# Writing 0.01 z + x back into PSUM, and adding PSUM to the rectified rows half by half

## The diff under test

VectorE writes 0.01 z + x in place into `ps_z` (or `ps_n` for edges), no longer into the SBUF tile that holds x. The addition to `yo` (or `nat`) then reads PSUM. For dense rows it is done per half, right after that half's `dense_c1`, no longer once per pair at the tail. TensorE's next write to the same PSUM bank waits for the addition (d_y, e_y), no longer for the step before it (d_u, e_u); counts of d_y are doubled.

```diff
--- before.py
+++ after.py
@@ -311,7 +311,7 @@
                     sp.wait_ge(d_1, 2 * (q - XR) + 2)
                 sp.dma_start(xtb[0:D, k, :], xt[q]).then_inc(l_xt[k], 16)
                 if q >= XR:
-                    sp.wait_ge(d_y, q - XR + 1)
+                    sp.wait_ge(d_y, 2 * (q - XR) + 2)
                 if q < NQ - 1:
                     sp.dma_start(xn[:, k, :], x_q[q]).then_inc(l_xn[k], 16)
                 else:
@@ -422,7 +422,7 @@
                     return
                 pe.wait_ge(d_c1, 2 * q + h + 1)
                 if q >= 1:
-                    pe.wait_ge(d_u, 2 * (q - 1) + h + 1)
+                    pe.wait_ge(d_y, 2 * (q - 1) + h + 1)
                 for j in range(HJ):
                     last = nc.tensor.matmul(ps_z[:, h, row(j)], c1t[:, q % 2, cols(h * HJ + j)], wr2[:, :],
                                             start=True, stop=True)
@@ -468,7 +468,7 @@
                 pe.wait_ge(b_c1d, c + 1)
                 pe.wait_ge(b_scan, c + 1)
                 if c >= 1:
-                    pe.wait_ge(e_u, c)
+                    pe.wait_ge(e_y, c)
                 else:
                     pe.wait_ge(a_nc, NCH)
                 for r in range(TPC):
@@ -717,8 +717,8 @@
                 dve.wait_ge(d_r, 2 * q + h + 1)
                 if h == 0:
                     dve.wait_ge(l_xn[k], 16 * (q // XR) + 16)
-                t = xn[:, k, halfrow(h)]
-                V.scalar_tensor_tensor(out=t, in0=ps_z[:, h, 0:HJ * D], scalar=SLOPE, in1=t,
+                t = ps_z[:, h, 0:HJ * D]
+                V.scalar_tensor_tensor(out=t, in0=t, scalar=SLOPE, in1=xn[:, k, halfrow(h)],
                                        op0=ALU.mult, op1=ALU.add).then_inc(d_u, 1)
 
             def dense_c1(q, h):
@@ -728,17 +728,17 @@
                 t = c1t[0:D, q % 2, half(h)]
                 V.tensor_tensor(t, ps_1[0:D, h, :], t, ALU.max).then_inc(d_c1, 1)
 
-            def dense_y(q):
-                if not real(q):
-                    return
-                dve.wait_ge(d_u, 2 * q + 2)
-                t = yo[:, q % YR, :]
-                V.tensor_tensor(t, t, xn[:, q % XR, :], ALU.add).then_inc(d_y, 1)
+            def dense_y(q, h):
+                if not real(q):
+                    return
+                dve.wait_ge(d_u, 2 * q + h + 1)
+                t = yo[:, q % YR, halfrow(h)]
+                V.tensor_tensor(t, ps_z[:, h, 0:HJ * D], t, ALU.add).then_inc(d_y, 1)
 
             def dense_stats(q):
                 if not real(q):
                     return
-                dve.wait_ge(d_y, q + 1)
+                dve.wait_ge(d_y, 2 * q + 2)
                 if q >= 2:
                     dve.wait_ge(d_std, q - 1)
                     dve.wait_ge(d_shift, q - 1)
@@ -767,15 +767,16 @@
                     dense_shift(d - 2)
                     dense_u(d - 1, 0)
                     dense_c1(d, 0)
+                    dense_y(d - 1, 0)
 
             def dense_mid(steps):
                 for d in steps:
                     dense_u(d - 1, 1)
                     dense_c1(d, 1)
+                    dense_y(d - 1, 1)
 
             def dense_tail(steps):
                 for d in steps:
-                    dense_y(d - 1)
                     dense_stats(d - 1)
                     dense_norm(d - 2)
 
@@ -810,12 +811,12 @@
             def edge_y(c):
                 dve.wait_ge(b_nc, c + 1)
                 dve.wait_ge(l_dst[c % RD], 64 * (c // RD) + 64)
-                u = g_dst[:, c % RD, :]
-                V.scalar_tensor_tensor(out=u, in0=ps_n[:, 0:TPC * D], scalar=SLOPE, in1=u,
+                u = ps_n[:, 0:TPC * D]
+                V.scalar_tensor_tensor(out=u, in0=u, scalar=SLOPE, in1=g_dst[:, c % RD, :],
                                        op0=ALU.mult, op1=ALU.add).then_inc(e_u, 1)
                 dve.wait_ge(e_u, c + 1)
                 t = nat[:, c * TPC:(c + 1) * TPC, :]
-                V.tensor_tensor(t, t, u.rearrange("p (r d) -> p r d", r=TPC), ALU.add).then_inc(e_y, 1)
+                V.tensor_tensor(t, u.rearrange("p (r d) -> p r d", r=TPC), t, ALU.add).then_inc(e_y, 1)
 
             def edge_stats(c):
                 dve.wait_ge(e_y, c + 1)
```

## What the kernel has to compute

```python
def _egnn_conv(x, src, dst, edge_attr, W_msg, W_edge, W_root, b):
    msg = x[src] @ W_msg + edge_attr @ W_edge
    agg = segment_max(msg, dst, num_segments=x.shape[0])
    agg = where(isneginf(agg), 0.0, agg)
    return agg + x @ W_root + b
c1 = leaky_relu(_egnn_conv(x, src, dst, edge_attr, W1_msg, W1_edge, W1_root, b1))
c2 = leaky_relu(_egnn_conv(c1, src, dst, edge_attr, W2_msg, W2_edge, W2_root, b2))
out = layernorm(x + c2)      # over 96 features, eps 1e-5
```

## The kernel as it stood

| | before |
|---|---|
| time, median of 3 | 1302.89 us |
| the profiled execution's time / its span | 1300.07 / 1297.9 us |
| busy: PE, DVE, ACT, POOL | 1025.2, 811.4, 691.7, 986.8 us |
| mean granted TensorE clock | 0.733 |
| L239 gather g_src<-in_x (x196), POOL | 188.9 us, mean 964 ns |
| L249 scatter agg_table<-nat (x196), POOL | 203.9 us, mean 1040 ns |
| L239 gather g_src<-agg_table (x196), POOL | 193.7 us, mean 988 ns |
| L239 gather g_dst<-in_x (x196), POOL | 194.4 us, mean 992 ns |
| L249 scatter out<-nat (x196), POOL | 205.1 us, mean 1047 ns |
| L721 DVE xn<-ps_z,xn 128x384 (x196) | 108.9 us, mean 556 ns |
| L736 DVE yo<-yo,xn 128x768 (x98) | 92.6 us, mean 945 ns |
| L814 DVE g_dst<-ps_n,g_dst 128x384 (x49) | 27.3 us, mean 557 ns |
| L818 DVE nat<-nat,g_dst 128x384 (x49) | 27.3 us, mean 558 ns |
| L798 DVE xe<-rt 96x512 (x49) | 33.7 us, mean 688 ns |

### One profiled run, no edit

How to read it: one execution, slowest core, us unless ns; L and a number is a source line. 1 busy time by engine, 2 the same in 40 slices (tenths; PEclk the granted TensorE clock), 3 DMA queues, 4 the chain that set the end, 5 groups by cost and what they waited for, 6 DMA issues and landing times.

```text
span 1297.9 us, 16475 instructions
## 1 busy us (share of the span) xinstructions
PE 1025.2 (79%) x4312; PEld 683.9 (53%) x4312; DVE 811.4 (63%) x1763; ACT 691.7 (53%) x1685; POOL 986.8 (76%) x986
## 2 busy tenths in 40 slices
PE   3677566768999999568888788888888889999910
PEld 1333333335666666346666556666566666666610
DVE  4223233326777777548778777787877787777720
ACT  1323234435666666425666666666666677666620
POOL 7777777777777777777777777777777778777775
PEclk9878688886555555578888888888988886555555
DMA  7999889856767777725555555555555536777520
GB/s 221 310 323 312 281 289 325 266 122 192 215 207 210 211 218 219 227 81 161 160 163 159 156 155 156 158 167 163 171 155 156 159 110 183 216 218 210 164 72 29
DMA packets 106083, 248.88 MB, mean 192 GB/s; under 512 B 26656, under 2 KB 27552, under 8 KB 105992
## 3 DMA queue, kind: packets, MB, share of 16 engines
q1 hardware_dynamic: 67432, 161.21, 41.4%
q0 software_dynamic: 31360, 48.23, 15.1%
q10 hardware_dynamic: 7200, 38.40, 7.8%
HBM read 141.94 MB, written 105.80 MB: 191 GB/s over the span
## 4 chain that ended last, share of the span: by engine, by line
POOL 28%; PE 28%; issue 16%; ACT 14%; DVE 7%; DMA 5%; DVEq 0%; ACTq 0%; POOLq 0%; SPq 0%
POOL agg_table L249 12%; POOL g_src L239 12%; ACT yo L567 7%; PE ps L417 7%; PE ps_z L427 7%; PE ps_n L475 3%; PE ps_t L403 3%; PE ps_m L407 3%; PE ps_n L476 3%; DMA agg_table<-nat,end_i 3%; ACT nat L629 2%; POOL g_dst L239 2%; POOL out L249 2%; DVE yo L736 2%; DVE stat L747 2%
## 5 line engine op out<-in xcount | busy, mean ns | idle before, releaser
L427 PEld LDWEIGHTS ps_z<-wr,c1t 97*128 97x128 f32 x1568 | 304.7, 277 | 132.7 <-issue 90.4
L417 PE MATMUL ps<-xtb,wr 97*96 97x512 f32 x392 | 303.4, 868 | 0.0
L427 PE MATMUL ps_z<-wr,c1t 97*128 97x96 f32 x1568 | 300.0, 357 | 3.9 <-DVE c1t L729 3.9
L249 POOL DMA_INDIRECT out<-nat,end_i x196 | 205.1, 1047 | 59.8 <-issue 51.8
L249 POOL DMA_INDIRECT agg_table<-nat,end_i x196 | 203.9, 1040 | 59.8 <-issue 55.2
L567 ACT ACTIVATE yo<-yo,shift,rstd 128x96 f32<-128x96 f32 x654 | 243.8, 457 | 0.5 <-DVE shift L710 0.5
L239 POOL DMA_INDIRECT g_src<-agg_table,src_i x196 | 193.7, 988 | 60.9 <-issue 56.1
L239 POOL DMA_INDIRECT g_dst<-in_x,own_i x196 | 194.4, 992 | 59.7 <-issue 59.7
L239 POOL DMA_INDIRECT g_src<-in_x,src_i x196 | 188.9, 964 | 60.9 <-issue 58.5
L694 DVE TENSOR_TENSOR_SCAN mx<-mask,mx,ps_m 96x512 f32<-96x512 f32 x96 | 122.1, 1272 | 158.5 <-PE ps_m L407 158.4
L729 DVE TENSOR_TENSOR c1t<-ps,c1t 96x512 f32<-96x512 f32 x196 | 134.3, 685 | 76.6 <-ACT c1t L541 76.6
(11 more groups left out here) (58 smaller groups left out, 1195.9 us busy)
## 6 DMA issues: line engine op xcount, KB each, us to landing
xtb<-in_xt SPq DMA_DIRECT2D x98, 384.0 KB, 4.6
agg_table<-zero ACTq DMA_DIRECT2D x50, 750.0 KB
xn<-in_x SPq DMA_DIRECT2D x97, 384.0 KB, 3.3
out<-yo SPq DMA_DIRECT2D x97, 384.0 KB, 3.8
mask<-mask_row SPq DMA_DIRECT2D x98, 192.0 KB, 5.2
root_keep<-rt SPq DMA_DIRECT2D x49, 192.0 KB, 4.9
rt<-root_keep SPq DMA_DIRECT2D x49, 192.0 KB, 4.7
xe<-in_eat SPq DMA_DIRECT2D x98, 64.0 KB, 4.9
```

The lines of the kernel that those rows point to most:

```text
L249: nc.gpsimd.indirect_dma_start(out=rows, out_offset=bass.IndirectOffsetOnAxis(ap=end_i[:, t:t + 1], axis=0), in_=nat[:, t, :], in_offset=N ...
L417: nc.tensor.matmul(ps_1[0:D, h, :], wr1[:, :], xtb[:, k, half(h)], start=True, stop=True).then_inc(d_1, 1)
L427: last = nc.tensor.matmul(ps_z[:, h, row(j)], c1t[:, q % 2, cols(h * HJ + j)], wr2[:, :], start=True, stop=True)
```

## On the chip

Run time went down by 3.5%.

| | before | after |
|---|---|---|
| time, median of 8 runs | 1301.49 us (1299.77 to 1303.89) | 1256.72 us (1255.57 to 1257.14) |
| span of the profiled run | 1297.9 us | 1254.1 us |
| busy PE / DVE / ACT / POOL | 1025.2 / 811.4 / 691.7 / 986.8 us | 1011.8 / 815.1 / 693.7 / 937.7 us |

The ratio is 0.9653, 95% interval 0.9642 to 0.9664: faster by 44.8 us. GpSimd's busy time fell by 49.1 us; VectorE's rose by 3.7.

A forecast was written before the change was run, and what follows sets the result against it. GpSimd's back-to-back indirect DMAs were taken as the bound; shorter table scatters (14 us), output scatters (12), second-layer gathers (7) and first stage (2) sum to 35 us, giving 1268 us, 8 times in 10 within 1254 to 1289.

The forecast's parts named there:

- GpSimd bounds this kernel.: Every busy stage: GpSimd issues indirect DMAs back to back, 0.30 us between them, a plain one 0.96 us, so 1.26 each.
- One long scatter per dense pair, 6.71 us apart, because of the addition.: Scatters: one starting 0.42 us into VectorE's addition of two SBUF tiles takes 1.36 us for 0.96, once per dense pair.
- The table scatters get 14 us shorter and the first stage 2.: Table stage: 35 pairs at 0.4 us give 14 us, of 16 us above plain scatters; first stage gives 2.
- The output scatters are 17 us above plain ones: Output stage: scatters of 1047 ns against 960, 17 us, of which 12 us are counted as gain.
- The second-layer gathers are 18 us above plain ones: Second-layer stage: gathers of 988 and 992 ns against about 944; 12 us without the leaky relu's third, 7 counted.
- The 0.56 us per chunk that the half in front of the edge scale might have cost: Second-layer stage: first half addition precedes the edge scale ScalarE awaits; the rival charges 33 chunks, 18 us.
- TensorE's new wait loses little.: Dense pairs: TensorE's new wait for the addition ends near its issue, with little lost; no size given.
- The rival, 1321 us: Long scatters have another cause and stay, edge-scale delay adds 18 us; no own chance, slower by over 0.2% got 0.06.

## Review

### Why the prediction was right

The forecast was 1268 us, 1254 to 1289; measured were 1256.7, near the low end. The direction and the mechanism held, and the gain was 44.8 us where 35 were summed.

The main cause: in this kernel GpSimd issues 980 indirect DMAs one after another, and VectorE's additions of two SBUF tiles lengthened the DMA issues that they met: all 98 additions of the dense rows lengthened one, and 30 issues were lengthened under an addition of the edges. Reading one operand from PSUM ended that. The number that shows it: with 0.01 z + x written to and read from SBUF again, and halves, order and waits left as changed, the kernel took 1288.9 us and not 1256.7, while the addition itself took 0.545 us against 0.544. A useless addition put into each pair of the changed kernel shows the same for the read alone: from PSUM it cost 2 us, from SBUF 10.6.

- *"GpSimd bounds this kernel."* Right. Its busy time fell by 49.1 us and the span by 43.8; of the rest, 4 us went into a longer wait for the last table scatters to land (6.5 us between the last table scatter's start and the first gather's, 2.5 before; why they landed later is not shown). With 40 us more work on VectorE from PSUM the time rose by 2 us only.
- *One long scatter per dense pair, 6.71 us apart, because of the addition.* Right. Each of the 98 dense additions lengthened one DMA, by 46.9 us in all, and the longest durations of both scatter groups went from 2.2 and 2.36 us to 1.04 and 1.47. The Trainium skill, page "SBUF — State Buffer", section "SBUF: two separate sides", says that VectorE and GpSimd share one pair of SBUF ports by an exclusive lock, which an operation with two SBUF inputs takes against a GpSimd instruction that reads SBUF, and that whichever starts first has it for its whole instruction. The trace agrees with the first part (1.36 us of scatter under such an addition, 0.96 under one that reads PSUM) and not with the second: a scatter that had begun 0.53 us before the addition was held up by 1.35 us all the same. That the DMA issue reads SBUF is not shown by a run here.
- *The table scatters get 14 us shorter and the first stage 2.* Right: from the first table scatter to the last it was 15.4 us less, and the first stage ended 3.4 us earlier.
- *The output scatters are 17 us above plain ones, "of which I count 12, since some of their longest durations don't look like this pattern".* This term was undersized: the stage got 16.1 us shorter. The long ones were the same pattern met at another moment. At 1092.72 us a scatter took 2.31 us; the dense addition had begun 0.53 us into it, not before it, and there too the scatter was over 0.84 us after the addition's end.

```profile
1092.72 2.31 POOL L249 DMA_INDIRECT out<-nat,end_i  x1 [0.30 <-issue]
...
1093.25 0.94 DVE L736 TENSOR_TENSOR yo<-yo,xn 128x768 f32<-128x768 f32 x1
```

- *The second-layer gathers are 18 us above plain ones; a third of that belongs to the leaky relu and stays, and of the other 12 us only 7 count, since computing is nearly as slow.* This was undersized twice. The leaky relu's share was 1.9 us and not 6 (4.2 us in the changed kernel), and computing kept up: from the first gather to the first output scatter the stage took 454.8 us for 467.7, 12.9 less (8.9 with the longer wait ahead of it). The 0.56 us per chunk that the half in front of the edge scale might have cost did not show.
- *TensorE's new wait loses little.* Right: eight waits for the addition, 7.2 us in all, and GpSimd waited in none of them. It is right because of the halves and their early place. With the same PSUM operand and one addition for both halves at the tail, TensorE waited 198.7 us and the kernel took 1475.7 us, while GpSimd's DMAs were as short as in the changed kernel.
- *The rival, 1321 us: the long scatters have another cause and stay.* They went: the mean scatters took 961 and 965 ns for 1040 and 1047.

What the forecast had not seen is that the shorter addition alone is worth something. Split in two at the tail with both operands in SBUF, the addition gave 1286.0 us for 1300.8 in the runs beside it: GpSimd gets in after the first half, and no scatter is lengthened by more than 0.45 us any more, where ten were before. In the change this adds nothing, since the PSUM operand already takes the stall away: with it and one whole addition GpSimd was busy for 936.3 us, with halves for 937.7.

### What to carry to other kernels

Where GpSimd issues DMAs back to back, look in the timeline for issues longer than the median and at what VectorE does then: here, but for 0.2 us, it was always an operation with two SBUF inputs. Moving one operand to PSUM, with the halves that this needed, gave 3.5% for more work on VectorE. Where no operand can be moved, splitting the operation gives a part: here 14.8 us of time. A PSUM bank that is held longer has to be given back before TensorE comes round to it; half by half and early that was nearly free, as a whole at the tail it cost 219 us (1475.7 against 1256.7).

### What the runs showed of the hardware

- A DMA issue that starts during an addition of two SBUF tiles ends 0.82 to 0.84 us after the addition's end (405.78 and 406.62 us), as if it were held from 0.12 us after its start, since a plain one takes 0.96. Exceptions are issues that start in the addition's last 0.1 us and some that start within 0.03 us of its start. The Trainium skill, page "SBUF — State Buffer", section "A bandwidth-pool intuition that's wrong (but worth ruling out)", gives "blocked until DVE-end + ~115 ns" for a software-issued DMA beside a copy; the traces here have no such copy, and I read their 0.84 us as the rest of the issue after the release.
- The hold can also come later. An addition that began 0.33 us after an issue lengthened it by 0.16 us, and the issue ended 0.24 us after the addition (397.17 and 396.93); another, 0.53 us after, by 1.35 us. Why the one cost so much less than the other stays open.
- VectorE is held too, but seldom and briefly. The 98 dense additions of the kernel before took 943 to 959 ns, whatever GpSimd did. But with the useless addition from SBUF, 15 of its 98 took 0.60 to 0.62 us for 0.545; each had begun 0.01 to 0.03 us before a DMA issue, which took its plain 0.95 to 0.96 us. So small a lead doesn't settle who is held: with the addition split in two at the tail and both operands in SBUF, most of those that began 0.01 to 0.02 us before an issue held it up. The useless addition from PSUM never took more than 0.56 us.
- VectorE's batch-norm statistics (one SBUF input) and scalar_tensor_tensor with one PSUM input ran beside DMA issues of 0.96 us. In the changed kernel no issue was lengthened by more than 0.09 us beside them, unless it also met the leaky relu.
- The phases lock. In the table stage of the kernel before, 33 dense additions in a row met a scatter that began 0.40 to 0.42 us into them. The pairs come 6.72 us apart in the changed kernel too (384.65 and 391.37 us), so the scatters don't set this interval. Five plain scatters take 6.3 us of it (5 x 1.26), and the stall of 0.41 us fills the rest. The loss there is thus not that of chance overlaps; that it would settle at this value for other lengths of the addition is an inference, which fits the two halves in SBUF (table scatters of 1027 and 1031 ns for 1040).
